# Two attention blocks over 16 sequences: biases folded into the weights, z normalised on VectorE and turned by DMA, a step of its own for each operation

**Profile.** One profiled execution on the slowest core, in us unless ns is written; L12 is line 12 of the kernel. 1 busy time (PEld: TensorE's weight loads), 2 busy tenths in 40 slices (PEclk: granted clock), 3 DMA queues, 4 the chain that ended last, 5 costly groups with the idle time before them and its releaser, 6 DMA issues.

```text
span 344.4 us, 7428 instructions
## 1 busy us (share of the span) xinstructions
PE 318.7 (93%) x2328; PEld 249.6 (72%) x2328; DVE 275.5 (80%) x903; ACT 262.8 (76%) x587; POOL 184.6 (54%) x396
## 2 busy tenths in 40 slices
PE   2579999999999999999999999999999999997944
PEld 2238677777777887778777887778887777776622
DVE  4555899888888888996889888988888888867743
ACT  4244777888888888888868888899989888877741
POOL 1251565666655555666563755666566666533070
PEclk9969999999999999999999999999999999999978
DMA  7799100100000000000000011111111112100001
GB/s 221 209 377 342 36 19 0 26 10 15 16 18 15 17 16 17 17 17 17 8 10 15 3 43 45 42 29 30 48 49 46 49 47 47 48 32 30 30 4 61
DMA packets 16583, 18.26 MB, mean 53 GB/s; under 512 B 1760, under 2 KB 14752, under 8 KB 16544
## 3 DMA queue, kind: packets, MB, share of 16 engines
q1 hardware_dynamic: 15280, 17.12, 16.4%
q10 hardware_dynamic: 1264, 0.66, 0.8%
HBM read 13.55 MB, written 4.23 MB: 52 GB/s over the span
## 4 chain that ended last, share of the span: by engine, by line
PE 85%; DVE 5%; DMA 3%; POOL 2%; issue 2%; ACT 1%; SPq 0%; POOLq 0%; DVEq 0%
PE ps_qv L1096 24%; PE ps_eo L1209 12%; PE ps_zk L1079 11%; PE ps_att L1154 8%; PE ps_y L1173 8%; PE ps_qy L1189 4%; PE ps_qv L1100 4%; PE ps_eo L1129 4%; PE ps_zk L1064 4%; PE ps_qy L1113 4%; DMA m1r<-in_mask_row 1%; DMA m_row<-mask_rows 1%; PE ps_y L1050 1%; PE ps_att L1050 1%; POOL x_plus L579 1%
## 5 line engine op out<-in xcount | busy, mean ns | idle before, releaser
L524 POOL TENSOR_SCALAR y_ve<-y_mv 128x2 f32<-128x2 f32 x32 | 6.7, 208 | 89.6 <-DVE y_mv L871 89.5
L1096 PE MATMUL ps_qv<-w_hi,z_hi 128*128 128x512 f16 x128 | 49.3, 385 | 5.1 <-DVE bias_hi_lo L703 5.1
L1096 PE MATMUL ps_qv<-w_lo,z_hi 128*128 128x512 f16 x128 | 49.3, 385 | 0.0
L1096 PE MATMUL ps_qv<-w_hi,z_lo 128*128 128x512 f16 x128 | 49.1, 384 | 0.0
L552 POOL TENSOR_SCALAR k_add<-m_row,ck 128x256 f32<-128x256 f32 x64 | 42.7, 676 | 9.1 <-DMA m_row<-mask_rows 9.1
L764 DVE SCALAR_TENSOR_TENSOR z_lo<-ps_zk,z_hi 128x512 f16<-128x512 f32 x32 | 22.0, 689 | 26.7 <-ACT z_hi L317 26.7
L579 POOL TENSOR_TENSOR x_plus<-x_all,row_b 128x512 f32<-128x512 f32 x32 | 40.6, 1271 | 0.0
L408 ACT ACTIVATE z<-x_all,x_shift,x_rstd 128x256 f32<-128x256 f32 x64 | 34.6, 588 | 7.4 <-POOL x_shift L529 7.4
L1209 PE MATMUL ps_eo<-wo_hi,g_hi 128*128 128x256 f16 x128 | 35.5, 277 | 3.5 <-DVE x_all L892 1.7
L1173 PEld LDWEIGHTS ps_y<-att_e,eq_t 128*128 128x128 f32 x256 | 33.8, 190 | 6.1 <-issue 2.1
L1173 PE MATMUL ps_y<-att_e,eq_t 128*128 128x132 f32 (+1 forms) x256 | 34.7, 278 | 1.3 <-issue 1.3
(11 more groups left out here) (98 smaller groups left out, 869.4 us busy)
## 6 DMA issues: line engine op xcount, KB each, us to landing
m_row<-mask_rows SPq DMA_DIRECT2D x32, 128.0 KB, 3.2
out<-x_all SPq DMA_DIRECT2D x16, 256.0 KB, 2.2
x_all<-in_x SPq DMA_DIRECT2D x1, 2560.0 KB, 14.3
wemb<-in_w_emb SPq DMA_DIRECT2D x2, 1024.0 KB, 10.0
w_raw<-in_w_in SPq DMA_DIRECT2D x2, 768.0 KB, 6.5
x_all<-in_x SPq DMA_DIRECT2D x1, 1024.0 KB, 7.0
row_b<-in_rows SPq DMA_DIRECT2D x2, 384.0 KB, 7.1
x_all<-in_x ACTq DMA_DIRECT2D x2, 256.0 KB, 4.2
```

What stands on the lines that cost most here:

```text
L1096: last = mm(ps_qv[t][:, :], zz[p][:, c * S + t * P:c * S + (t + 1) * P], w[l][:, c * W + D:(c + 1) * W], start=(n == 0), stop=(n == 3 * C ...
```

**Starting point.**

| what | before |
|---|---|
| median of three runs | 347.56 us |
| the profiled execution | 346.21 us |
| its span, first to last instruction | 344.4 us |
| PE busy | 318.7 us (93%) |
| DVE busy | 275.5 us (80%) |
| ACT busy | 262.8 us (76%) |
| POOL busy | 184.6 us (54%) |
| mean granted clock of PE | 0.980 |

**Task.**

```
xn = layernorm(x) * w + b
q, k, v = xn @ Wq + bq, xn @ Wk + bk (masked), (xn @ Wv + bv) * mask
q = softmax over a head's columns;  k = softmax over the sequence
att = k^T v per head;  y = q att per head
h = layernorm(y) * (1 + scale) + shift    # with columns from silu(cond) @ W_emb + b_emb
x = x + silu(h) @ W_out + b_out
```

**Patch.**

- The biases go into the weights. z becomes 256 * (zn + 1): ACT casts z plus 256 (`z_plus`). Since the rows of zn sum to zero, a constant added to each column of a weight comes out as 256 times itself, so `weight_rows` computes, on PE with the 1/256 in `fold` and `kb`, what each column must be raised by for the layer norm's bias, the projection's bias and the column's own sum. DVE multiplies and adds that into `w_raw` (`full_weights`), ACT casts, DVE makes the rest. `k_addend`, the bias product of `project_qv`, and the tiles `ck`, `bias_row`, `bias_hi_lo`, `bias_sel` are gone.
- z is made on DVE (`x_normalise`, two tensor_scalar), cast from SBUF on ACT, and its two float16 halves are turned by two DMA transposes on SP's queue (`zt_hi`, `zt_lo`, 128 x 4 x 128). `turn_z` on PE is gone.
- `ps_qv` and `ps_y` are tensors of two banks, and q_maximum, q_shift, y_sums and y_divide work on both row tiles in one instruction. q_maximum now waits until ACT has read v from the same banks. The heads' sums of y lie behind each head's columns.
- The loads that SP issued between mask rows are issued by ACT, one after the other, ahead of its first computation. SP's queue has the mask rows and the turns, and the stores (`item(s, 60)`: behind all turns).
- Every operation has a distance of its own from the step's number: `do(residual, item(s, 13))` works on the item 13 back. The program runs to step 44; `finish` is gone. x_statistics is at 0, project_k at 0 and project_qv at 1 on PE, k_shift and q_maximum at 3 on DVE, attention_out at 5, y's operations at 7, gate at 10, project_out at 11, residual at 13.

The diff, cut to its core:

```diff
 @@ SP @@
+            sp.wait_ge(mask_rows_made, L)
+            for l in range(L):
+                sp.dma_start(mask_dram[l], m_add[l][:, :]).then_inc(mask_rows_out, 16)
...
+            def turn_z_high(a):
+                j, p = a.index, a.parity
+                sp.wait_ge(z_hi_ready, j + 1)
+                turned_z_free(a)
+                sp.dma_start_transpose(zt_hi[p][:, :].rearrange("p (m r) -> p m r", r=P), z_hi[p][:, :])\
+                  .then_inc(zt_hi_in[p], 16)
...
+            def step(s):
+                do(mask_row, item(s, 1))
+                do(turn_z_low, item(s, 1))
+                do(store, item(s, 60))
+                do(turn_z_high, item(s, 0))
 @@ ACT @@
+            load_sequences(2, 4, x_in[2])
+            load_chunked(wo_raw[0], w_out[0], C, w_late_in[0])
+            load_chunked(wemb[0], w_emb[0], EC, w_late_in[0])
+            load_chunked(w_raw[1], w_in[1], C, w_in_s[1])
+            load(row_b[1][:, :], rows[1].partition_broadcast(P), rows_in[1])
+            load_sequences(6, B - 6, x_in[3])
+            load_chunked(wo_raw[1], w_out[1], C, w_late_in[1])
+            load_chunked(wemb[1], w_emb[1], EC, w_late_in[1])
...
-                nc.scalar.activation(z_hi[p][:, :], ps_zk[:, :], ACT.Copy, scale=Z_SCALE).then_inc(z_hi_ready, 1)
+                nc.scalar.activation(z_hi[p][:, :], z[p][:, :], ACT.Identity, bias=z_plus[:, 0:1]).then_inc(z_hi_ready, 1)
 @@ DVE @@
+            def full_weights(l, first, n, row, full):
+                for c in range(C):
+                    w = w_raw[l][:, c * W + first:c * W + first + n]
+                    vec.scalar_tensor_tensor(w, w, lnw[l][:, c:c + 1], row, ALU.mult, ALU.add).then_inc(full, 1)
...
+            def x_normalise(a):
...
+                for t in range(T):
+                    last = vec.tensor_scalar(part(z[p], t), part(sequence_of(a), t), x_mv[p][:, 2 * t:2 * t + 1],
+                                             x_rstd[p][:, t:t + 1], ALU.subtract, ALU.mult)
+                last.then_inc(z_ready, 1)
...
-                vec.scalar_tensor_tensor(z_lo[p][:, :], ps_zk[:, :], Z_SCALE, z_hi[p][:, :], ALU.mult, ALU.subtract)\
+                vec.scalar_tensor_tensor(z_lo[p][:, :], z[p][:, :], Z_SCALE, z_hi[p][:, :], ALU.add, ALU.subtract)\
...
+            def step(s):
...
+                do(q_shift, item(s, 4))
...
+                do(y_sums, item(s, 7))
+                do(k_shift, item(s, 3))
...
+                do(y_divide, item(s, 7))
...
+                do(x_normalise, item(s, 1))
...
+                do(residual, item(s, 13))
+                do(y_statistics, item(s, 7))
...
+                do(gate, item(s, 10))
+                do(att_scale, item(s, 5))
...
+                do(z_low, item(s, 1))
+                do(y_aggregate, item(s, 7))
...
+                do(x_statistics, item(s, 0))
+                do(g_low, item(s, 11))
+                do(q_maximum, item(s, 3))
+                if s == 1:
+                    mask_rows()
+                do(x_aggregate, item(s, 0))
+                do(k_sums, item(s, 3))
 @@ PE @@
+            def weight_rows(l):
...
+                for c in range(C):
+                    mm(k_weight_row, part(fold[l], c, P), w_raw[l][:, c * W:c * W + D], start=(c == 0), stop=False)
+                for d in range(C):
+                    last = mm(part(k_weight_row, d, P), part(kb[l], d, P), ident[:, :], start=False, stop=(d == C - 1))
...
-                        if n == 0:
-
-                            mm(ps_qv[t][:, :], bias_sel[:, :], bias_hi_lo[l][:, :], start=False, stop=False)
...
+                pe.wait_ge(zt_hi_in[p], 8 * (j - p) + 16)
+                pe.wait_ge(zt_lo_in[p], 8 * (j - p) + 16)
...
+            def step(s):
+                do(attention_out, item(s, 5))
+                if s == 4:
+                    weight_rows(1)
+                do(project_out, item(s, 11), item(s, 3))
+                do(turn_exp_q, item(s, 3), item(s, 8))
+                do(attend, item(s, 3))
+                do(project_qv, item(s, 1), 0)
+                if s == 6:
+                    film_products(1)
+                do(project_qv, item(s, 1), 1)
+                do(turn_exp_k, item(s, 2), item(s, 11))
+                do(turn_y, item(s, 7), item(s, 3))
+                do(project_k, item(s, 0))
+                if s == 1:
+                    film_products(0)
```

More of the change, by code:

```diff
@@ L146, in two_layers @@
         g_hi, g_lo = pair("g_hi", [P, N], F16), pair("g_lo", [P, N], F16)
-        ps_zk = bank("ps_zk")
-        ps_qv = [bank(f"ps_qv{t}") for t in range(T)]
+        ps_k = bank("ps_k")
+        ps_qv = bank("ps_qv", T)
         ps_eo = bank("ps_eo")
@@ L195, in two_layers, with item, do, sequence_of @@
         block = ctx.enter_context(nc.Block())
[L197 to L211, removed]
+        def item(front, back):
+            return Item(front - back, B, L)
+        def do(operation, a, *rest):
+            if a.exists:
+                operation(a, *rest)
         def part(tile, i, width=D):
             return tile[:, i * width:(i + 1) * width]
+        def sequence_of(a):
+            return x_all[:, a.sequence * N:a.sequence * N + N]
         @block.sync
@@ L270, in _ @@
+            for s in range(LAST + 60):
+                step(s)
             sp.wait_ge(out_out, 16 * B)
@@ L504, in _ @@
+            for s in range(LAST + 10):
+                step(s)
         @block.gpsimd
         def _(pool):
-            pool.wait_ge(neg_half_made, 1)
+            pool.wait_ge(consts_made, 1)
             def indicators_in_place():
@@ L843, in y_sums @@
-                last.then_inc(y_rsum_ready, 1)
+                vec.reciprocal(r, sums).then_inc(y_rsum_ready, 1)
             def y_divide(a):
@@ L1101, in project_qv, with turn_exp_k @@
                         n += 1
                 last.then_inc(qv_done[t], 1)
-            def turn_exp_q(a):
+            def turn_exp_k(a, bank_before):
+                j, p = a.index, a.parity
+                if a.layer == 0:
+                    pe.wait_ge(ek_ready, j + 1)
+                else:
+                    pe.wait_ge(ek_scaled, j - B + 1)
+                if bank_before.exists:
+                    pe.wait_ge(x_new, bank_before.index + 1)
+                elif j > 0:
+                    pe.wait_ge(ek_row_ready, j)
+                for t in range(T):
+                    for c in range(C):
+                        last = turn(ps_eo[:, t * D + c * P:t * D + (c + 1) * P],
+                                    ek[p][:, c * S + t * P:c * S + (t + 1) * P], ident[:, :])
+                last.then_inc(ekr_done, 1)
@@ new lines, in project_out @@
+            def project_out(a, bank_before):
+                j, p, l = a.index, a.parity, a.layer
+                pe.wait_ge(g_hi_ready, j + 1)
+                pe.wait_ge(g_lo_ready, j + 1)
+                if a.starts_layer:
+                    pe.wait_ge(wo_ready, l + 1)
+                if bank_before.exists:
+                    pe.wait_ge(ek_row_ready, bank_before.index + 1)
+                else:
+                    pe.wait_ge(x_new, j)
+                for t in range(T):
+                    n = 0
+                    for c in range(C):
+                        for gg, w in ((g_hi, wo_hi), (g_hi, wo_lo), (g_lo, wo_hi)):
+                            last = mm(part(ps_eo, t), gg[p][:, c * S + t * P:c * S + (t + 1) * P], part(w[l], c),
+                                      start=(n == 0), stop=(n == 3 * C - 1))
+                            n += 1
+                last.then_inc(o_done, 1)
@@ L1285 @@
+            for s in range(LAST + 11):
+                step(s)
 def kernel(**inputs):
```

999 lines of the change are left out of this document (396 added, 603 removed).

**Outcome.** The kernel now needs 2.8% less time.

The changed kernel takes 337.12 us (median of four runs, 336.77 to 337.74), the kernel before 347.35 in the same session: a ratio of 0.972 (95% interval 0.967 to 0.978), 10.2 us less. The forecast was 333 (range 315 to 356). The profiled execution has a span of 335.5 us, 8.9 less than before. Where the executions of one kernel in a session fall into a faster group and a slower one with a lower granted clock, a ratio uses the faster group alone.

The account below looks back on a forecast made before the run. TensorE was taken to bound the middle, VectorE 1.1 us behind. Span 344.4 - 27.0 + 2.3 + 11.9 + 4 - 6 = 329.6 us, profiled 331.4, a gain of 14.8; from the median 347.56 that is 333 (range 315 to 356).

Parts of the forecast that it names:

- TensorE's 27.0 us and the period: Middle: bias products and z transposes go, 0.87 us per item, 27.0 in all; period 8.5 us instead of 9.26.
- The wide operations: VectorE: wide y_n, q_sub and q_max plus one reciprocal for two save together about 0.5 us per item.
- Rival A: Middle: VectorE takes over, each period waits for one whole x_plus, 9.4 us; 352 us in all; chance 0.16.
- The start: Before the first ps_qv product: late loads hold ScalarE, z_high at about 21.1 us instead of 9.17; +11.9 us.
- rival C: Start: ScalarE isn't held by its DMA issues; 321 us in all; chance 0.12.
- again about 10: Start: time from z_high to the first ps_qv product, 9.9 us before, expected about 10 again.
- that list: Start, from z_high to first ps_qv product: z_hi 0.6, z_lo 0.7, x_stats and m_adds 1.3, mask stores and row, turn about 3.
- Filling and closing: Pipeline ends: filling adds 4 us; the last 36 us hold 6 of waits instead of 12.8, giving -6.
- The turns by DMA: SP's queue, two per item: each turn taken as 3.2 us, costing nothing in the middle.
- rival B: Middle: SP's queue becomes the bound as turns go one after the other; period 9.6, 367 us; chance 0.20.

Follow-up runs that it names:

- the run with x_plus moved: Changed kernel with GpSimd's x_plus placed behind x_scale in its step, beside VectorE's operations on PSUM instead of the gate: 332.15 us, 0.957 to the kernel before.
- the run with x_plus pinned: Changed kernel with x_plus behind x_scale and also waiting for g_lo of its own item: 331.69 us, 0.954 to the kernel before.
- the doubled turns: Changed kernel with every DMA turn of z done twice, second into an unread tile, products waiting for both: 339.02 us, 0.974 to the kernel before.

**Why the prediction was right, and where it was not.**

The sign and the range held. The profiled time was forecast as 331.4 and came out as 337.42: 6 us of the 14.8 gained did not come, and the start alone missed by 6.1. Step by step:

- **TensorE's 27.0 us and the period.** Right in kind, a little small: 0.87 was counted off per item, and 0.95 is seen once VectorE is out of the way (9.29 to 8.34 in the second layer; 9.26 to 8.31 of products in the first). The rest is `attend`, which the prediction left as it was: its eight products take 0.97 us to the next before and 0.89 now (two rows each). In the changed kernel VectorE leads with 8.51 and 8.43, against a forecast of 8.5. The reason was the one named, a loss to x_plus, but the parts were not, and that their sum came out is partly luck: one loss is 0.7 us and not 0.3, in most steps and at the gate, while VectorE's own work is 7.8 us, below the 7.9 to 8.3 forecast. The wide operations gave 0.2 and not 0.5; x_normalise costs 0.64 (142.48 to 143.12 in the changed kernel) and not 0.55; z_lo from SBUF takes 0.68 and not 0.1 less than its 0.69. What brought VectorE below the forecast all the same is argued only: back to back its 0.68 us operations follow each other after 0.60, and in the kernel before, with gaps between them, they counted with their whole length.

```profile
186.98 1.14 PE L1154 MATMUL ps_att<-ek_row,v 128*128 128x128 f32 x8
187.95 0.38 PE L1096 MATMUL ps_qv<-w_hi,z_hi 128*128 128x512 f16 x1
...
294.17 1.06 PE L1102 MATMUL ps_att<-ek_row,v 128*128 128x128 f32 x8
295.06 0.38 PE L1018 MATMUL ps_qv<-w_hi,zt_hi 128*128 128x512 f16 x1
```

- **Rival A** (a whole x_plus of 1.27 waited for) is the mechanism at work, at little more than half the price. The Trainium skill's rule (SBUF — State Buffer, section Who interferes with whom), that the later comer waits for the whole instruction of the other engine, fits the order of events: the gate that starts behind x_plus ends 0.55 us after it, near its own 0.67, and y_z, which starts 0.04 behind the gate, takes 0.50 longer. x_normalise, which the prediction put among the contenders by that rule, lost nothing where the run with x_plus moved has it beside x_plus (139.08, x_plus until 139.31: 0.73 us for the pair, as in the changed kernel). What keeps the price at 0.72 is that x_plus has already run for 0.43 us when the gate is due; in the kernel before it had run for 1.03, and the price was 0.12.
- **The start is the step that failed in size.** z_high at 21.1 was forecast, 21.65 measured, by the mechanism named (an issue held for 10.24 us; rival C is out). But from z_hi to the first ps_qv product "again about 10" was 15.4 us: the start costs 18.0 us more than before (37.04 against 19.07) and not 11.9. The items with a price in that list (z_hi, z_lo, statistics and m_add, a turn) come to 5.6, which left some 4.4 for the mask stores and a mask row. Measured were 2.5 us up to the stores, 6.9 from there to the issue of z_lo's turn (24.17 to 31.11), since the turn stands in SP's queue behind a fetch that waits until the stores have landed (the longer one after 6.2 us), 3.4 for the turn, and 2.5 for the twelve products of k, which the list left out. TensorE, idle for 22 us, ran these at the lower of its two clock levels: 34.52 to 37.04, at 1.2 GHz (granted clock 0.50), against 1.31 us later, at 2.4. The runs gave 3.0 us back with the mask rows early, 8.6 with the loads late as well, and 13.5 with the big load in pieces.
- **Filling and closing.** Together with the middle these were forecast at -27.0 + 2.3 + 4 - 6 = -26.7 us, and -26.9 came (-8.9 less the start's 18.0). That agreement is luck, since errors of 7 to 8 us cancel in it. The time after the last products of k (291.5) is 44.0 us and not 36: the TensorE work in it is 29.6 us by pitches, as forecast, and the waits are 14.4 us and not 6. Against that, TensorE's own work fell by about 30 us over the 32 items and not 27.0, by the 0.95 above, and while the pipeline fills it has no waits to speak of (busy 72.87 of 72.96 us from 37.04 on), where 4 us were forecast. What it loses there it loses to its clock, 0.94 over that stretch: behind 32 products of 16 columns (the embedding's, 41.66 to 45.15) the twelve products of q and v take 4.28 us instead of 2.59, at a granted clock of 0.66 (45 to 50 us). The kernel before has such a stretch too (0.60 from 17.20 to 25.80). About 1 us stays unexplained. Of the closing waits, 1.5 us are the gates of 1.40 to 1.65 us, by the run with x_plus pinned; the rest is the way of each item through VectorE, GpSimd and ScalarE, and wasn't taken apart.
- **The turns by DMA.** 2.4 and 3.0 us in the middle, with 3.2 taken; no product waits for one there, and rival B is refuted by the doubled turns. In the changed kernel's start it held nearly too (3.4 us from the issue at 31.11 to the product; the longest turns of z_lo and z_hi took 4.9 and 5.9). In the runs that moved the turns in among the loads the longest of z_lo took 7.4 to 10.2 us. The Trainium skill (VectorE: DVE Perf Modes, section The three transpose paths) gives 1309 ns for one 128x128 block by DMA; the prediction's estimate from it, four blocks in a row at 5.2 us, is about twice what these rows show for a 128x512 turn in float16.

**What to carry to other kernels.**

An issue costs its engine whatever the queue is behind with, so the biggest load goes last, in pieces, and on an engine (or at a time) where nobody waits behind it; and a transfer on the critical path must not be issued just after a big load. When one engine's work is cut until another is level with it, look for the pair of instructions on VectorE and GpSimd that meet in every step, and move the one on the engine with time to where the other works from PSUM. A sum that comes out right over a pipeline's filling, middle and end says little about each: check the stretches one by one.

**What the runs showed of the hardware.**

- A DMA turn of 128 x 512 float16 from SBUF to SBUF holds its queue's engine for 1.19 us to issue and lands after 2.4 to 3.0 us; behind a 2.6 MB load it took 10.2 us.
- An issue held ScalarE for 10.24 us behind a 2.6 MB load, and the same issue for 0.46 us with that load after it.
- The gate, which reads two SBUF tensors on VectorE, and GpSimd's operations on SBUF delay whichever comes second: the gate by 0.72 us behind x_plus, y_z by 0.50 behind the gate. x_plus beside operations that read PSUM was 1.27 us long, as alone, and x_normalise, with one SBUF tensor, lost nothing beside it.
- VectorE's gain from one wide operation in place of two is about 0.05 us, since two short ones overlap: two q_max of 256 columns are followed after 0.66 us (139.95 to 140.61), the wide one after 0.60 (139.69 to 140.29).
